# Score masks of a causal attention placed behind the row-maximum products of the same step

## The chip, the cores and the metric

One Trainium2 chip, all 8 cores. Every core runs the same program of one launch, and no core waits for another inside it. The metric is the device time of the slowest core in microseconds (us); the profile page is that of the slowest core, here core 4.

## What is computed

A decoder layer on `x` (4 x 512 x 256): a causal self-attention with 16 heads of 64, a second attention (causal, 16 heads of 16, plus one over a context of 1024 rows), and a feed-forward part with quantised weights and a depthwise convolution. Each is added to its input and normalised. Only the first attention is touched:

```python
q = (x @ Wq).reshape(N, S, HEADS, HEAD_DIM).transpose(0, 2, 1, 3)
k = (x @ Wk).reshape(N, S, HEADS, HEAD_DIM).transpose(0, 2, 1, 3)
logits = jnp.einsum('nhid,nhjd->nhij', q, k) * scale
causal = 1000000000.0 * (jnp.tril(jnp.ones((S, S))) - 1.0)
attn = jax.nn.softmax(logits + causal, axis=-1)
out = jnp.einsum('nhij,nhjd->nhid', attn, v)
```

## The kernel before

The program is written by hand, one instruction list for each engine, tied by semaphores. Nothing reorders instructions of an engine but the hand that wrote them. TensorE works on the first attention from about 50 to 147 us of the span.

**Heads and steps.** The loop runs over 16 heads, and each head n has three steps (n, 0), (n, 1), (n, 2); `score_unit(t)` writes one step. A step first computes transposed scores of its part of the triangle (`score`, L770): pairs of products in fp32 words, L782 and L784, into a bank of `ps_s`, and then adds the causal mask on the diagonal blocks with a product of a bf16 identity and a bf16 mask, L787. The last mask product of a step raises `scored`. ScalarE waits for `scored`, takes the exponential (L1272) and raises `exped`; VectorE (step 0, L1450) or GpSimd (steps 1 and 2, L1844) splits off the low part, and two steps later TensorE multiplies with the values (`weigh`, 20 or 10 products, L811).

**Rows of maxima.** The softmax needs the maximum of each row ahead of its score step. So TensorE also computes the scores of later heads in the other orientation (`row_unit`, L740) into `ps`: products L749, then their masks L752, and then `row_ready` is raised for VectorE's maxima (L1432). Head m has two such units: `row_unit(m, 0)` with products of 512, 384 and 128 columns, `row_unit(m, 1)` with one of 256. `row_unit(n+2, 1)` stands in step (n, 0), `row_unit(n+3, 0)` in step (n, 2). Then `turn_max(n+2)` (L767) transposes the negated maxima, VectorE copies them (L1444), and a small DMA (`max_row`, L635) puts them beside the keys for `score(n+2, 0)`.

**Slots and loads.** Queries and keys of a head sit in one of four slots; head m uses slot m % 4. SyncE (SP) issues the loads in its own fixed order. The first load of the next head for a slot (`load_qk`, two DMAs at L626, 256 KB each, SBUF to SBUF) overwrites what head n's score products read, so SP waits for `scored` of step (n, 2) (L652) before it loads head n+4. `row_unit(n+4, 0)`, which stands in step (n+1, 2), waits for the full count of `loaded` of that slot and for `row_read`. There are 12 such loads, for n = 0 to 11. Behind each, SP waits for `max_kept`, issues `max_row` of head n+2, and then the second part of head n+4 (`load_second`, L630).

**Between.** `between(n, u)` puts other work in the middle of a step: transposes of feed-forward weights in heads 0 and 1, four fp32 products of a projection (L870) in steps (2, 1) to (5, 1), four transposes (L736) in step 1 of heads 6, 7, 10, 11, 14 and 15. The projections make heads 2 to 5 longer than the later ones.

The order of a step on TensorE is set in `score_unit` alone, L904.

Of the kernel before, what the change touches and what calls it, by code (L numbers as in the profile page):

```python
# [32 lines left out]
H = 16  # L33
# [16 lines left out]
WIDE_U, WIDE_R, WIDE_LAG, WIDE_RING = len(WIDE_UNITS), len(WIDE_ROW_UNITS), 2, 4  # L50
# [240 lines left out]
def decoder_layer(nc, a, out):  # L291
    ctx = ExitStack()
    with ctx:
        def sb(name, shape, dt, scope=ctx):
            return scope.enter_context(nc.sbuf_tensor(name, shape, dt))
# [29 lines left out]
        rows = sb("bias_rows", [P, 2, D], F32)  # L325
# [212 lines left out]
        def bank1(n):  # L538
            return (ps_s if n % 4 < 2 else ps_o)[:, n % 2, :]

        def bank2(n):
            return ps[:, n % 4, :]
# [184 lines left out]
        def _(eng):  # L727
# [10 lines left out]


            def row_unit(n, r):  # L740

                s = n % GRP
                if r == 0:
                    eng.wait_ge(loaded[s], (n // GRP + 1) * 32)
                if n * WIDE_R + r > 1:
                    eng.wait_ge(row_read, n * WIDE_R + r - 1)
                for qt, bank, c in WIDE_ROW_UNITS[r]:
                    w = P * (qt + 1)
                    eng.matmul(ps[:, bank, c:c + w], qk1[:, s, 0, qt * P:(qt + 1) * P], qk1[:, s, 1, 0:w],  # L749
                               start=(c == 0), stop=True, skip_group_check=True)  # L750
                for qt, bank, c in WIDE_ROW_UNITS[r]:
                    mm = eng.matmul(ps[:, bank, c + qt * P:c + P * (qt + 1)], identb[:, :], mask_q[:, :],  # L752
                                    start=False, stop=True, skip_group_check=True)
                mm.then_inc(row_ready, 1)

            def turn_max(n):
                eng.wait_ge(maxed, n + 1)
                if n:
                    eng.wait_ge(max_kept, n)

                if n < 4:
                    eng.wait_ge(i_kept, (4, 4, 6, 8)[n])
                elif n - 4 < 2 * (8 - EARLY):
                    eng.wait_ge(p1_dve, 8 + 2 * EARLY + n - 3)
                elif sum(1 for head, _ in WIDE_TURNS if head + 1 < n):
                    eng.wait_ge(y1t_kept, sum(1 for head, _ in WIDE_TURNS if head + 1 < n))
                eng.transpose(ps[0:2 * TT, 3, 0:P], nmx[:, n % GRP, :, :].bitcast(F32).rearrange("p r t -> p (r t)"),  # L767
                              ident[:, :]).then_inc(max_turned, 1)

            def score(n, u):  # L770
                s = n % GRP
                if u == 0:
                    eng.wait_ge(max_rows[s], (n // GRP + 1) * 16)
                    eng.wait_ge(second_loaded[s], (n // GRP + 1) * 16)
                if n * WIDE_U + u > 1:
                    eng.wait_ge(exped, n * WIDE_U + u - 1)
                bank = (n * WIDE_U + u) % 2
                sub = slice(0, WIDE_MAX_ROW + 2)
                for j, c in WIDE_UNITS[u]:
                    q0 = j * P  # L780
                    dst = ps_s[:, bank, c:c + S - q0]
                    eng.matmul(dst, qk1[:, s, 1, q0:q0 + P], qk1[:, s, 0, q0:S], start=(c == 0), stop=False,  # L782
                               skip_group_check=True)
                    eng.matmul(dst, qk2[sub, s, 0, q0:q0 + P], qk2[sub, s, 1, q0:S], start=False, stop=True,  # L784
                               skip_group_check=True)
                for j, c in WIDE_UNITS[u]:
                    mm = eng.matmul(ps_s[:, bank, c:c + P], identb[:, :], mask_k[:, :],  # L787
                                    start=False, stop=True, skip_group_check=True)
                mm.then_inc(scored, 1)
# [33 lines left out]
            for n in range(10):  # L823
                free(own1, n, p1_act, p1_dve)
                bank = bank1(n)
# [48 lines left out]
            for n in range(10, N1):  # L874
                if n in (N1 - 3, N1 - 2):
                    for r in range(WIDE_R):
                        row_unit(n - N1 + 3, r)
                if n == N1 - 1:
                    turn_max(0)
                if 16 <= n < 20:  # L880
                    turn_ffn(n - 16)
                free(own1, n, p1_act, p1_dve)
                project(n, bank1(n))
            turn_max(1)
            row_unit(2, 0)
            eng.wait_ge(p1_dve, 8 + 2 * EARLY)

            def between(n, u):


                k = 2 * n + u - 1
                if u and k < 4:
                    turn_ffn(4 + k)
                elif u == 1 and 2 <= n < 2 + 2 * (8 - EARLY):
                    eng.wait_ge(max_kept, n + 2)
                    project(N1 + n - 2, ps[:, 3, :])
                elif (n, u) in WIDE_TURNS:

                    c = WIDE_TURNS[n, u]
                    eng.wait_ge(stored, 4 * (c // 2) + 4)  # L900
                    eng.wait_ge(max_kept, min(n + 2, H))
                    turn(ps[:, 3, :], lambda t: y1[:, t, c * P:(c + 1) * P]).then_inc(y_turned, 1)

            def score_unit(t):  # L904
                n, u = divmod(t, WIDE_U)
                score(n, u)
                if u == 0 and n + 2 < H:
                    row_unit(n + 2, 1)
                between(n, u)
                if u == 2 and n + 3 < H:  # L910
                    row_unit(n + 3, 0)
                if u == 2 and n + 2 < H:
                    turn_max(n + 2)

            for t in range(WIDE_LAG):
                score_unit(t)
            for t in range(H * WIDE_U):
                if t + WIDE_LAG < H * WIDE_U:
                    score_unit(t + WIDE_LAG)
                weigh(*divmod(t, WIDE_U))  # L920
# [255 lines left out]
            for n in range(N3):  # L1176
# [3 lines left out]
                bank = bank2(n)  # L1180
# [799 lines left out]
```

## Time and profile before

| | us |
|---|---|
| median of 3 runs | 374.33 |
| the runs | 364.42, 374.33, 374.55 |
| the profiled execution | 362.27 |
| its span on the slowest core (core 4) | 360.7 |
| spans of all cores | 355.7 to 360.7 |
| TensorE busy (2523 products) | 313.2, 87% of the span |
| TensorE weight loads busy | 217.2, 60% |
| VectorE, ScalarE, GpSimd busy | 215.0, 153.0, 81.1 |

A time of a row is counted from the start of the span. Products on TensorE are pipelined: the start of one to the start of the next is what one costs, and the durations in the rows overlap. A wait is printed in brackets behind the row that ended it, with what released it. PEld rows are weight loads, which run beside products.

### The profile page before, as it was taken

What the parts mean: (1) busy time and instruction counts of PE and PEld (TensorE: products, weight loads), DVE (VectorE), ACT (ScalarE), POOL (GpSimd) and SP (SyncE); (2) the same over time, 40 slices, a digit from 0 to 9 for tenths busy, and PEclk for the clock granted to TensorE, in tenths of its full rate; (3) what the DMA queues carried; (4) which work ended last, traced back from release to release, by engine and by line L of the source; (5) the groups of instructions that cost most, each with busy time, mean ns of one, the idle gap of its engine ahead of it and who ended that gap; (6) DMA issues with size and microseconds to landing.
All of it is one profiled execution on the core that took longest, in us unless ns stands there. A gap on an engine that the chain in (4) does not pass through costs nothing.

```text
span 360.7 us, 7953 instructions; the slowest of 8 cores (355.7 to 360.7 us)
## 1 busy us (share of the span) xinstructions
PE 313.2 (87%) x2523; PEld 217.2 (60%) x2523; DVE 215.0 (60%) x453; ACT 153.0 (42%) x291; POOL 81.1 (22%) x110
## 2 busy tenths in 40 slices
PE   5869898899998989999887899999999999897262
PEld 4334344776687878877545666866866766544121
DVE  0166967665657754256285787466567272484845
ACT  2234343333243334513321234566567777535630
POOL 2134800312232233890000000110110000006800
PEclk9989999999999999999998999999999999999769
DMA  6868393654567754706232111220430000000000
GB/s 146 260 182 195 63 237 75 134 120 104 128 140 171 155 119 122 231 2 123 62 70 56 42 25 32 57 67 2 89 82 11 2 1 3 0 2 0 0 1 31
DMA packets 21719, 30.14 MB, mean 84 GB/s; under 512 B 6576, under 2 KB 14512, under 8 KB 21680
## 3 DMA queue, kind: packets, MB, share of 16 engines
q1 hardware_dynamic: 21680, 29.63, 35.1%
q8 instruction: 23, 0.38, 0.5%
q14 instruction: 16, 0.13, 0.1%
HBM read 10.39 MB, written 0.26 MB: 30 GB/s over the span
## 4 chain that ended last, share of the span: by engine, by line
PE 68%; DVE 8%; issue 6%; DMA 6%; ACT 4%; DVEq 3%; POOLq 3%; POOL 1%; SPq 1%; ACTq 0%
PE ps_o L1127 8%; PE ps L1102 7%; PE ps_o L811 5%; DMA qk<-qk 4%; PE ps L951 4%; PE ps_s L1058 3%; PE ps_o L870 3%; POOLq L1895 2%; PE ps_s L782 2%; PE ps_o L843 2%; PE ps L749 2%; PE ps L979 2%; PE ps_s L870 2%; PE ps L870 2%; PE ps_s L784 2%
## 5 line engine op out<-in xcount | busy, mean ns | idle before, releaser
L1366 ACT ACTIVATE probs<-ps 128x520 f32<-128x520 f32 (+1 forms) x80 | 50.8, 648 | 47.4 <-PE ps L1102 35.9
L1272 ACT ACTIVATE p_wide<-ps_s 128x512 f32<-128x512 f32 (+1 forms) x48 | 25.3, 527 | 49.5 <-PE ps_s L787 48.7
L1844 POOL TENSOR_TENSOR pl_wide<-p_wide 128x512 f16<-128x512 f32 (+1 forms) x32 | 25.9, 826 | 77.0 <-ACT p_wide L1272 77.0
L1432 DVE TENSOR_REDUCE mx<-ps 128x1 f32<-128x512 f32 (+1 forms) x64 | 28.1, 483 | 13.0 <-PE ps L752 12.9
L1638 DVE TENSOR_REDUCE mx_half<-ps_s 128x1 f32<-128x512 f32 x43 | 28.4, 686 | 8.1 <-PE ps_s L1058 7.8
L811 PE MATMUL ps_o<-v,p_wide 128*128 128x64 bf16 (+1 forms) x480 | 29.7, 193 | 0.3 <-POOL pl_wide L1844 0.3
L1102 PE MATMUL ps<-qpad_c,keys_c 128*128 128x260 f32 x128 | 28.9, 312 | 1.0 <-ACT qpad_c L1338 0.9
L811 PEld LDWEIGHTS ps_o<-v,p_wide 128*128 128x128 bf16 x480 | 26.8, 98 | 3.8 <-issue 2.7
L811 PE MATMUL ps_o<-v,pl_wide 128*128 128x65 bf16 x320 | 28.1, 193 | 0.0
L1102 PEld LDWEIGHTS ps<-qpad_c,keys_c 128*128 128x128 f32 x128 | 21.2, 189 | 9.5 <-issue 7.5
L1127 PE MATMUL ps_o<-probs,vc 128*32 128x260 f32 x256 | 24.1, 393 | 1.0 <-ACT sums L1318 1.0
L782 PE MATMUL ps_s<-qk 128*128 128x512 f32 (+1 forms) x64 | 23.9, 373 | 0.8 <-DMA qk<-nm 0.8
L1134 PE MATMUL ps_o<-w1t,identb 128*128 128x512 bf16 x82 | 20.6, 398 | 0.0
L811 PEld LDWEIGHTS ps_o<-v,pl_wide 128*128 128x128 f16 x320 | 20.6, 97 | 0.0
L1058 PE MATMUL ps_s<-keys_c,qpad_c 128*128 128x512 f32 x43 | 18.0, 437 | 2.7 <-DVE mx_half L1638 1.9
L1894 POOL TENSOR_SCALAR tq<-hpad,convw 128x256 f32<-128x256 f32 x8 | 8.1, 1011 | 54.4 <-DVE hpad L1739 54.4
L749 PE MATMUL ps<-qk 128*128 128x512 f32 (+1 forms) x64 | 17.4, 353 | 3.0 <-DMA qk<-qk 3.0
L784 PE MATMUL ps_s<-qk 98*128 98x512 f32 (+1 forms) x64 | 19.1, 324 | 0.0
L1450 DVE TENSOR_TENSOR pl_wide<-p_wide 128x512 f16<-128x512 f32 x16 | 11.1, 693 | 6.9 <-ACT p_wide L1272 6.8
L1820 POOL TENSOR_TENSOR v<-r,v 128x512 bf16<-128x512 f32 x8 | 9.7, 1208 | 23.8 <-ACT v L1235 23.8
L1638 DVE TENSOR_REDUCE mx_half<-ps_o 128x1 f32<-128x512 f32 x21 | 14.2, 683 | 1.3 <-PE ps_o L1058 1.3
L749 PEld LDWEIGHTS ps<-qk 128*128 128x128 f32 x64 | 11.2, 193 | 5.5 <-issue 4.9
(277 smaller groups left out, 665.2 us busy)
## 6 DMA issues: line engine op xcount, KB each, us to landing
qk<-qk SPq DMA_DIRECT2D x48, 256.0 KB, 3.6
keys_c<-st_ck SPq DMA_DIRECT2D x8, 256.0 KB, 3.7
wv<-in_L_attn_Wv SPq DMA_DIRECT2D x2, 512.0 KB, 8.0
w1n<-in_L_ffn_w SPq DMA_DIRECT2D x1, 1024.0 KB, 10.4
w2n<-in_L_ffn_w SPq DMA_DIRECT2D x1, 1024.0 KB, 6.2
wq<-in_L_attn_Wq SPq DMA_DIRECT2D x1, 1024.0 KB, 5.2
wk<-in_L_attn_Wk SPq DMA_DIRECT2D x1, 1024.0 KB, 6.6
wo<-in_L_attn_Wo SPq DMA_DIRECT2D x1, 1024.0 KB, 7.7
```

The costliest lines, as they stand in the source:

```text
L749: eng.matmul(ps[:, bank, c:c + w], qk1[:, s, 0, qt * P:(qt + 1) * P], qk1[:, s, 1, 0:w], start=(c == 0), stop=True, skip_group_check=True)
L782: eng.matmul(dst, qk1[:, s, 1, q0:q0 + P], qk1[:, s, 0, q0:S], start=(c == 0), stop=False, skip_group_check=True)
L784: eng.matmul(dst, qk2[sub, s, 0, q0:q0 + P], qk2[sub, s, 1, q0:S], start=False, stop=True, skip_group_check=True)
L811: mm = eng.matmul(dst[:, 0:part.shape[1]], lhs, part, start=is_first, stop=is_last, skip_group_check=True)
L1058: mm = eng.matmul(bank, qpad_of(near, p, ab)[:, c0:c1], keys_of(near, p)[:, keys(half * TT, S)], start=True, stop=True)
L1102: mm = eng.matmul(bank[:, ab, c:c + w], keys_of(s.near, s.pair)[:, keys(j)], qpad_of(s.near, s.pair, ab)[:, q0:q0 + w], start=(x == 0), st ...
L1127: mm = eng.matmul(ps_o[V2 * strip:V2 * strip + V2, 0, q0:q0 + w], v, probs[:, s.t % PRING, ab, c:c + w], start=first, stop=last, skip_grou ...
L1272: eng.activation(p_wide[:, t % WIDE_RING, 0:w], ps_s[:, t % 2, 0:w], ACT.Exp, scale=SCALE1)\
L1366: eng.activation(probs[:, s.t % PRING, :, 0:w], score_bank(s)[:, :, 0:w], ACT.Exp, scale=SCALE2)\
L1432: op = eng.tensor_reduce(mx[:, s, qt:qt + 1], ps[:, bank, c:c + P * (qt + 1)], AX.X, ALU.max)
L1638: op = eng.tensor_reduce(mx_half[:, half, at:at + 1], bank, AX.X, ALU.max)
L1844: eng.tensor_tensor(pl_wide[:, s, 0:w], p_wide[:, s, 0:w], upper(p_wide[:, s, 0:w]), ALU.subtract)\
```

## The change

Each of `row_unit` and `score` is cut into its products and its masks. In steps (n, 0) and (n, 2) the order becomes: score products, row products, score masks, row masks. `between` of step (n, 2), which holds work in heads 0 and 1 only, now comes behind the row unit. The instructions are the same ones, with the same operands, and each wait stays ahead of the products that it stood ahead of. The other engines' lists are unchanged.

```diff
             def row_unit(n, r):
+                row_products(n, r)
+                row_masks(n, r)
+
+            def row_products(n, r):
...
+            def row_masks(n, r):
                 for qt, bank, c in WIDE_ROW_UNITS[r]:
...
-            def score(n, u):
+            def score_products(n, u):
...
+            def score_masks(n, u):
+                bank = (n * WIDE_U + u) % 2
                 for j, c in WIDE_UNITS[u]:
...
             def score_unit(t):
                 n, u = divmod(t, WIDE_U)
-                score(n, u)
-                if u == 0 and n + 2 < H:
-                    row_unit(n + 2, 1)
+                score_products(n, u)
+                rows = {0: (n + 2, 1), 2: (n + 3, 0)}.get(u, (H, 0))
+                if rows[0] < H:
+                    row_products(*rows)
+                score_masks(n, u)
+                if rows[0] < H:
+                    row_masks(*rows)
                 between(n, u)
-                if u == 2 and n + 3 < H:
-                    row_unit(n + 3, 0)
                 if u == 2 and n + 2 < H:
                     turn_max(n + 2)
```

TensorE's list around step (n, 2) of a later head, before (L782 and L784 are score products, L787 the score mask, L749 and L752 the row products and masks, `wide_loaded3` the semaphore of the slot's load):

```order
L782 MATMUL ps_s<-qk64 128x256 [waits wide_exped]
L784 MATMUL ps_s<-qk64 128x256
L787 MATMUL ps_s<-mask_k,identb 128x128
L749 MATMUL ps<-qk64 128x512 [waits wide_loaded3,wide_row_read]
L749 MATMUL ps<-qk64 128x384
L749 MATMUL ps<-qk64 128x128
L752 MATMUL ps<-mask_q,identb 128x128 x3
```

The same place after (the same instructions have the lines 789, 791, 797, 753 and 758):

```order
L789 MATMUL ps_s<-qk64 128x256 [waits wide_exped]
L791 MATMUL ps_s<-qk64 128x256
L753 MATMUL ps<-qk64 128x512 [waits wide_loaded3,wide_row_read]
L753 MATMUL ps<-qk64 128x384
L753 MATMUL ps<-qk64 128x128
L797 MATMUL ps_s<-mask_k,identb 128x128
L758 MATMUL ps<-mask_q,identb 128x128 x3
```

The score mask, which raises `scored`, has moved from ahead of the wait for the load to behind it and behind three products.

Step (n, 0) of a later head, before:

```order
L782 MATMUL ps_s<-qk64 128x512 [waits wide_max_rows1,wide_second_loaded1,wide_exped]
L784 MATMUL ps_s<-qk64 128x512
L787 MATMUL ps_s<-mask_k,identb 128x128
L749 MATMUL ps<-qk64 128x256 [waits wide_row_read]
L752 MATMUL ps<-mask_q,identb 128x128
```

and after:

```order
L789 MATMUL ps_s<-qk64 128x512 [waits wide_max_rows1,wide_second_loaded1,wide_exped]
L791 MATMUL ps_s<-qk64 128x512
L753 MATMUL ps<-qk64 128x256 [waits wide_row_read]
L797 MATMUL ps_s<-mask_k,identb 128x128
L758 MATMUL ps<-mask_q,identb 128x128
```

Here the three fp32 products stand together, and the two bf16 masks behind them.

## Rows read from the trace of the kernel before

**Rows 1.** Windows: PE, PEld, DVE, ACT, POOL busy, PEclk, DMA share, GB/s:
```profile
130.00:140.00 10.00, 8.28 (x136) 7.15 (x136) 5.56 (x18) 3.03 (x6) 3.22 (x4) 1.00 0.36 86
```

**Rows 2.** Timeline of PE, step (n, 2): start, length, what, [idle before <-releaser]:
```profile
89.35 0.71 PE L749 MATMUL ps<-qk 128*128 128x512 f32 x3
...
95.97 0.23 PE L787 MATMUL ps_s<-mask_k,identb 128*128 128x128 bf16 x1
96.01 0.71 PE L749 MATMUL ps<-qk 128*128 128x512 f32 x3
96.56 0.34 PE L752 MATMUL ps<-mask_q,identb 128*128 128x128 bf16 x3
...
102.15 0.71 PE L749 MATMUL ps<-qk 128*128 128x512 f32 x3 [0.60 <-DMA qk<-qk]
...
106.95 0.71 PE L749 MATMUL ps<-qk 128*128 128x512 f32 x3
...
111.80 0.70 PE L749 MATMUL ps<-qk 128*128 128x512 f32 x3 [0.24 <-DMA qk<-qk]
...
117.17 0.70 PE L749 MATMUL ps<-qk 128*128 128x512 f32 x3 [0.83 <-DMA qk<-qk]
...
132.75 0.70 PE L749 MATMUL ps<-qk 128*128 128x512 f32 x3 [1.29 <-DMA qk<-qk]
```

**Rows 3.** Waits of SP's queue: us in total, times, longest:
```profile
SPq L652 <- PE ps_s L787: 22.3, 12, 3.0
```

**Rows 4.** Timeline of SP's queue, the loads of `load_qk` (two DMAs a row):
```profile
96.33 1.26 SPq L626 DMA_DIRECT2D qk<-qk  x2
...
101.68 1.26 SPq L626 DMA_DIRECT2D qk<-qk  x2
...
107.28 1.26 SPq L626 DMA_DIRECT2D qk<-qk  x2
...
111.69 1.26 SPq L626 DMA_DIRECT2D qk<-qk  x2
...
127.23 1.26 SPq L626 DMA_DIRECT2D qk<-qk  x2
```

**Rows 5.** Chain that ended last, from 127 to 134 us: start, length, what:
```profile
127.89 4.62 DMA qk<-qk
132.50 0.25 issue
```

**Rows 6.** DMA queues from 107.3 to 111.8 us (packets, MB, share of 16 engines):
```profile
q1 hardware_dynamic: 299, 0.73, 74.2%
```

**Rows 7.** DMA queues from 98.9 to 99.4 us:
```profile
q8 instruction: 1, 0.02, 15.9%
```

**Rows 8.** DMA queues from 105.5 to 106.2 us:
```profile
q8 instruction: 1, 0.02, 12.7%
```

**Rows 9.** DMA queues from 114.2 to 114.8 us:
```profile
q8 instruction: 1, 0.02, 10.0%
```

**Rows 10.** DMA queues from 120.7 to 121.3 us:
```profile
q8 instruction: 1, 0.02, 15.1%
```

**Rows 11.** DMA queues from 128.2 to 129 us:
```profile
q8 instruction: 1, 0.02, 14.1%
```

**Rows 12.** Timeline of PE, step (n, 0) of a later head:
```profile
118.94 0.40 PE L784 MATMUL ps_s<-qk 98*128 98x512 f32 x1
119.18 0.23 PE L787 MATMUL ps_s<-mask_k,identb 128*128 128x128 bf16 x1
...
119.43 0.23 PE L752 MATMUL ps<-mask_q,identb 128*128 128x128 bf16 x1
119.50 0.26 PE L811 MATMUL ps_o<-v,p_wide 128*128 128x65 bf16 x3
```

**Rows 13.** Timeline of PEld, the same step:
```profile
119.19 0.20 PEld L749 LDWEIGHTS ps<-qk 128*128 128x128 f32 x1
```

**Rows 14.** Timeline of PE, the transpose of the maxima in step (2, 2):
```profile
77.17 0.27 PE L767 MATMUL ps<-ident,nmx 128*8 128x128 f32 x1 [0.23 <-DVE qk L1549]
```

## The prediction, made before the changed kernel ran

> **What bounds it now.** I read the windows first: late in the first attention TensorE is busy 8.28 of 10 us, VectorE 5.56, the others less, at a granted clock of 1.00, its upper level of 2.4 GHz [rows 1]. So TensorE sets the pace, and its idle time is what to ask about. The timeline of TensorE at step (n, 2) answers: the row products of four later heads begin 0.60, 0.24, 0.83 and 1.29 us late, each time released by the DMA that loads their slot [rows 2], 2.96 us in all. The waits of SP's queue give the other half: 12 loads wait for the score mask L787 [rows 3], and a load's issue follows that mask's start by 0.36 us (95.97 to 96.33) [rows 2, 4]. So there is a ring over two engines: mask, load, row products. It is slack today because the score mask of step (n, 2) stands ahead of the wait for the load: while TensorE waits for one load, the next is already on its way, and a load has more than a head to land.
>
> **How long a load takes.** From its issue to the row products: 107.28 to 111.80 is 4.52 us; 96.33 to 102.15 is 5.82, 111.69 to 117.17 is 5.48, 127.23 to 132.75 is 5.52 [rows 2, 4]. The chain shows the parts of the last: 4.62 from the end of the first issue to the landing, 0.25 more to the product [rows 5]. The queues tell short from long: while the short one ran, the data queue alone moved bytes [rows 6]; each of the three long ones has an instruction fetch (queue q8, 16 KB) inside it, about 99, 114.5 and 128.5 [rows 7, 9, 11]. The excess over 4.52 is 1.30, 0.96 and 1.00, mean 1.09. My reading is that the share of the load on the DMA engine that also serves the fetch lands that much later. A fetch 3.8 us behind the issue (105.5 against 101.68) cost nothing: the next row products, at 106.95, did not wait [rows 2, 4, 8]. The Trainium skill, "DMA: Bandwidth & Descriptors", section "Why a DMA increments its semaphore by 16 and not by 1", has it that a DMA runs on up to 16 engines which finish independently and counts as landed with the last; the trace agrees so far as one fetch goes with about 1.1 us more.
>
> **What the change takes away.** In step (n, 0), 14 times, the fp32 weight load of the row product (0.20 us from 119.19) has only a short mask product in front of it [rows 12, 13]. From L784 to L811 is 0.56 us. In the new order the fp32 load lies under a 512-column product, which takes 0.24 from L784 to L787; then 256 columns at half of that, 0.12, and two masks at 0.07 each (119.43 to 119.50), together 0.50 [rows 12]. So at least 0.06 is saved, and at most what the mask did not cover of the load, 0.20 - 0.07 = 0.13. I take 0.10, between the two. In step (n, 2), 13 times, the row products' first weight load stands behind a 256-column product and behind another fp32 load, so less of it is covered; I bound the gain by 0 and 0.13 and take nothing: in heads 0 and 1 the feed-forward transposes pass through ScalarE ahead of `turn_max`, in heads 2 to 5 `turn_max` waits for VectorE [rows 14], so what is won in front of them is waited out, and the later heads are bound by the load (below). What counts is step 0 of heads 1 to 5: 5 x 0.10 = 0.5 us. Gains of later heads fall into the wait for the load, that of step (13, 0) into VectorE's maxima behind the last row products.
>
> **What it moves.** The score mask of step (n, 2) now stands behind the wait for the load of head n+3 and behind three products. So `scored` is queued behind that wait, and on it depend ScalarE's exponential and SP's next load. The exponential has time, as its product with the values comes two steps later. The load has none. From the row products' start R the first mask starts 0.55 later (96.01 to 96.56), the issue 0.36 behind it, and the next row products cannot start before the load's 4.52 [rows 2, 4]. The ring closes: a head is no shorter than 0.55 + 0.36 + 4.52 = **5.43 us**, or 6.52 with a fetch. TensorE's own work of a head is less: 106.95 to 111.80 less its wait of 0.24 is 4.61, and 102.15 to 106.95 is 4.80 [rows 2]. In step (n, 0) the row product waits for `row_read` alone, which VectorE has given about a head before, and `scored` comes at most 0.2 later; I cost that at nothing, since the exponential's two steps cover it, and at 0.2 in 14 heads if they did not.
>
> Heads 2 to 5 carry the projections: 89.35 to 96.01 is 6.66 us [rows 2], which covers 6.52. They stay. From head 5 on the ring binds, for seven intervals, from 96.01 to 132.75, now 36.74 us [rows 2]:
>
> - seven at 5.43 are 38.0: **+1.3**
> - fetches. They belong to a place in TensorE's program, so they keep their distance from R. The load's issue moves from about R+0.3 to R+0.9. Three fetches that cost time lay between 1.0 (128.2 against 127.23) and 2.8 us (99.1 against 96.33) behind an issue, the one that did not at 3.8. Against the new issues they lie at 2.0 (98.9 - 96.01 - 0.9), 2.5 (105.5), 1.5 (114.2) and 2.6 (120.7), and the fifth (128.2) at 0.4 [rows 2, 4, 7 to 11]. Four inside: 4 x 1.09 = **+4.4**
> - gained before head 6: **-0.5**
>
> The sum is **+5.2**. After the last row products the work is the same and follows at the same distance, and no core waits for another. The profiled execution took 362.27 with a span of 360.7, so on its own scale 367.5. The median of the runs shown, 374.33, is 12.06 above it, the lowest is 364.42; the change adds the same microseconds wherever a run lies, and I name 374.33 + 5.2 = 379.5.
>
> **Rivals.** (a) *The load lands in time*, and the kernel gets faster. It decides at 4.61 - 0.91 = 3.70 us from issue to product: below that the ring never closes, most of today's 2.96 us of waits stays away too, and 0.06 to 0.13 is saved in 14 heads: from -0.8 to -4.4, I say -2.5, 371.8. Against it: the shortest load with a wait took 4.52 [rows 2, 4].
> The Trainium skill, "DMA: Bandwidth & Descriptors", section "Anatomy of one DMA", fits the time of a DMA issued by GpSimd as 2.0 us plus its bytes at 436 GB/s; for these 512 KB an estimated 3.2 us, by which this rival would come true. The measured 4.52 decides against it.
> (b) *The bare ring*: the new waits shift the fetches, or a fetch's cost hides: 1.3 - 0.5 = +0.8, 375.1. With it goes the case in which nothing measurable changes. Against it: fetches hit three of the seven loads today.
> (c) *More than the ring*, slower by over 2%. All seven loads late: 1.3 + 7 x 1.09 - 0.5 = +8.4, 382.7. For it speaks that data is now in flight where TensorE's program is always at the same place, against it that the rows show five fetches in seven heads. A second wait would cost as much: the small DMA of `max_row` is now issued while the load's data is moving in the same queue, and the scores of head n+2 wait for it; a head is 0.6 to 1.7 us longer, though, which covers about that much lateness. Idle time could also cost clock, but waits up to 1.29 left it at 1.00 [rows 1, 2].
>
> **Chances.** The forecast, with two to six late loads (+3.0 to +7.3), 0.68; (b) and no change 0.12; (a) 0.05; (c) 0.15. A measurement of this kernel can tell about 2%, 7.5 us, from no change. Slower by more is (c) and the edge of the forecast, 0.18. Faster by more comes from no case; I leave 0.02. Within: 0.80. The likeliest case's own range is 377.3 to 381.6 on the median. The range for the time must also hold the spread of the runs shown, since one kernel gave 364.42 and 374.55: from 364.42 with (b), and a little more, 366, to 374.55 + 8.4 = 383.
>
> **What would show it.** In the profile after: idle time in front of the row products (L753), released by the DMA, in seven heads and not four, in sum some 8 us and not 2.96; their starts 5.4 to 6.6 us apart; each load issued 0.9 us behind the row products' start and not 0.3; long loads again with a fetch inside. In step (n, 0) L791 to L821 takes 0.43 to 0.50, not 0.56. The ring is wrong if the row products' waits stay near 3 us, the fetch term if fewer than three loads take over 5 us, the saving if step (n, 0) keeps 0.56, and the whole sum if the time is lost behind the last row products.

## The result, and the profile after

| | before | after |
|---|---|---|
| median of 21 runs | 363.88 us | 367.30 us |
| ratio, 95% interval | | 1.0088 (1.0067 to 1.0109) |
| the profiled execution | 362.27 | 367.30 |
| its span, slowest core | 360.7 (core 4) | 365.8 (core 3) |

The change makes the kernel slower by 0.9%, about 3.2 us (2.4 to 4.0), below the 2% from which on, by the prediction, a measurement tells a change from none. The prediction had said +5.2 us, and named 379.5 because it added them to 374.33, the median of three runs; over 21 runs the kernel before takes 363.88. In some executions, whatever the kernel and two of those three among them, the cores of one die run some per cent longer at a lower granted clock, so every ratio here and below is of the other executions alone, while the medians are of all.

The page before, of core 4: the chain that ended last by engine, and the group of the row products with its idle time and what ended it.

```profile
PE 68%; DVE 8%; issue 6%; DMA 6%; ACT 4%; DVEq 3%; POOLq 3%; POOL 1%; SPq 1%; ACTq 0%
...
L749 PE MATMUL ps<-qk 128*128 128x512 f32 (+1 forms) x64 | 17.4, 353 | 3.0 <-DMA qk<-qk 3.0
```

The page after, of core 3, with the busy row of the engines ahead of the same two:

```profile
PE 314.2 (86%) x2523; PEld 219.4 (60%) x2523; DVE 214.0 (58%) x453; ACT 153.6 (42%) x291; POOL 82.5 (23%) x110
...
PE 61%; DMA 12%; DVE 7%; issue 6%; ACT 5%; DVEq 3%; POOLq 3%; SPq 2%; POOL 1%; ACTq 0%
...
L753 PE MATMUL ps<-qk 128*128 128x512 f32 (+1 forms) x64 | 15.8, 328 | 6.3 <-DMA qk<-qk 6.3
```

TensorE does as much as before (314.2 us against 313.2). What is new is 12% of the chain in a DMA, against 6%, and 6.3 us in front of the row products, against 3.0, all released by the load (0.5 of them early, at the row products of head 1). The timeline of TensorE after, core 3, step (n, 2) from head 5 on, answers to [rows 2]:

```profile
96.36 0.63 PE L753 MATMUL ps<-qk 128*128 128x512 f32 x3
...
102.46 0.70 PE L753 MATMUL ps<-qk 128*128 128x512 f32 x3 [0.66 <-DMA qk<-qk]
103.01 0.23 PE L797 MATMUL ps_s<-mask_k,identb 128*128 128x128 bf16 x1
...
107.92 0.70 PE L753 MATMUL ps<-qk 128*128 128x512 f32 x3 [0.56 <-DMA qk<-qk]
...
113.37 0.70 PE L753 MATMUL ps<-qk 128*128 128x512 f32 x3 [0.95 <-DMA qk<-qk]
...
119.05 0.70 PE L753 MATMUL ps<-qk 128*128 128x512 f32 x3 [1.22 <-DMA qk<-qk]
...
124.57 0.70 PE L753 MATMUL ps<-qk 128*128 128x512 f32 x3 [0.62 <-DMA qk<-qk]
...
129.99 0.70 PE L753 MATMUL ps<-qk 128*128 128x512 f32 x3 [0.50 <-DMA qk<-qk]
...
135.70 0.70 PE L753 MATMUL ps<-qk 128*128 128x512 f32 x3 [1.25 <-DMA qk<-qk]
```

Seven waits in place of four, 5.76 us in all in place of 2.96. The intervals are 6.10, 5.46, 5.45, 5.68, 5.52, 5.42 and 5.71. One round of the ring, in the chain of core 3 after (start, length, what):

```profile
124.57 0.70 PE ps L753 x3
125.28 0.09 PE ps_s L797
125.36 0.02 issue
125.38 0.02 SPq L652
...
125.48 0.61 SPq L626
126.09 0.04 issue
126.13 3.61 DMA qk<-qk
129.74 0.25 issue
129.99 0.70 PE ps L753 x3
```

Three products, the mask, SP's issue, the load, and the products again: 0.91 from the products to the issue and 4.51 from there on, 5.42 us.

The same stretches on all 8 cores (row products' starts, from TensorE's timeline of each core) give the account. "Heads 0 to 5" runs from the row products of head 2, which stand ahead of the loop, and ends at the row products of step (5, 2), "seven intervals" runs from there to those of step (12, 2), where the last load with a wait is used; medians over cores, with the lowest and highest behind:

| us | before | after |
|---|---|---|
| heads 0 to 5 | 37.75 (37.5 to 37.85) | 37.25 (36.97 to 37.46) |
| seven intervals | 36.1 (35.5 to 36.74) | 39.33 (39.02 to 39.49) |
| from there to the last `turn_max` | 5.00 | 5.17 |
| waits for loads in the seven | 1.6 to 2.96, in 3 or 4 | 5.46 to 5.92, in 7 |

-0.5, +3.2 and +0.2 make about +2.9 of the +3.2 us.

### The profile page after: what moved, and what is told of

Read it like the earlier page. It is cut to its first block, busy times and chain, and to the rows that moved or that the text cites. A ratio compares the mean times of both kernels' runs of the same rounds, so it can differ in the third digit from the quotient of the medians.

```text
span 365.8 us, 7953 instructions; the slowest of 8 cores (360.0 to 365.8 us)
## 1 busy us (share of the span) xinstructions
PE 314.2 (86%) x2523; PEld 219.4 (60%) x2523; DVE 214.0 (58%) x453; ACT 153.6 (42%) x291; POOL 82.5 (23%) x110
## 4 chain that ended last, share of the span: by engine, by line
PE 61%; DMA 12%; DVE 7%; issue 6%; ACT 5%; DVEq 3%; POOLq 3%; SPq 2%; POOL 1%; ACTq 0%
DMA qk<-qk 9%; PE ps L1114 8%; PE ps_o L1139 8%; PE ps L963 4%; PE ps_s L1070 3%; PE ps_o L821 3%; DMA wv<-in_L_attn_Wv 2%; POOLq L1907 2%; PE ps_o L853 2%; PE ps L753 2%; PE ps L991 2%; PE ps L880 2%; PE ps_s L1062 2%; PE ps_s L789 2%; PE ps_s L853 1%
## 5 line engine op out<-in xcount | busy, mean ns | idle before, releaser
L821 PE MATMUL ps_o<-v,p_wide 128*128 128x64 bf16 (+1 forms) x480 | 29.7, 193 | 0.3 <-POOL pl_wide L1856 0.3
L821 PEld LDWEIGHTS ps_o<-v,p_wide 128*128 128x128 bf16 x480 | 26.9, 98 | 3.6 <-issue 2.7
L821 PE MATMUL ps_o<-v,pl_wide 128*128 128x65 bf16 x320 | 28.1, 193 | 0.0
L1114 PEld LDWEIGHTS ps<-qpad_c,keys_c 128*128 128x128 f32 x128 | 22.0, 195 | 9.5 <-issue 7.5
L753 PE MATMUL ps<-qk 128*128 128x512 f32 (+1 forms) x64 | 15.8, 328 | 6.3 <-DMA qk<-qk 6.3
L1070 PE MATMUL ps_s<-keys_c,qpad_c 128*128 128x512 f32 x43 | 18.8, 456 | 2.5 <-DVE mx_half L1650 1.7
L821 PEld LDWEIGHTS ps_o<-v,pl_wide 128*128 128x128 f16 x320 | 20.6, 97 | 0.0
L791 PE MATMUL ps_s<-qk 98*128 98x512 f32 (+1 forms) x64 | 19.1, 324 | 0.0
## 6 DMA issues: line engine op xcount, KB each, us to landing
w1n<-in_L_ffn_w SPq DMA_DIRECT2D x1, 1024.0 KB, 12.1
```

The source lines that it names most:

```text
L821: mm = eng.matmul(dst[:, 0:part.shape[1]], lhs, part, start=is_first, stop=is_last, skip_group_check=True)
L1070: mm = eng.matmul(bank, qpad_of(near, p, ab)[:, c0:c1], keys_of(near, p)[:, keys(half * TT, S)], start=True, stop=True)
L1114: mm = eng.matmul(bank[:, ab, c:c + w], keys_of(s.near, s.pair)[:, keys(j)], qpad_of(s.near, s.pair, ab)[:, q0:q0 + w], start=(x == 0), st ...
```

## The experiments

The experiments that were timed ran beside the kernel before on the same chip, and each ratio is against that.

**Which half of the change costs.** Each step's new order was built alone.

```diff
 e1_step0
-                rows = {0: (n + 2, 1), 2: (n + 3, 0)}.get(u, (H, 0))
+                rows = {0: (n + 2, 1)}.get(u, (H, 0))
...
+                if u == 2 and n + 3 < H:
+                    row_unit(n + 3, 0)
 e2_step2
-                rows = {0: (n + 2, 1), 2: (n + 3, 0)}.get(u, (H, 0))
+                rows = {2: (n + 3, 0)}.get(u, (H, 0))
...
+                if u == 0 and n + 2 < H:
+                    row_unit(n + 2, 1)
```

> Only step (n, 0) has the new order; step (n, 2) is as before. Theory A (the ring: in step (n, 2) the score mask, on which the next slot load waits, stands behind the wait for the load of the slot before): the ring is open as before, four or so waits for the load in heads 6 to 12, and the 0.10 us a head of step 0 is won in heads 1 to 5 and partly later: 0.5 to 1.3 us faster than before, ratio 0.9965 to 0.9985. Theory B (the loss is made in step 0, where the exponential's signal comes behind one more product, or by three fp32 products in a row): the loss of about 3 us stays, ratio about 1.008.

> Only step (n, 2) has the new order; step (n, 0) is as before. Theory A: the ring is closed, seven waits, row products 5.4 to 5.7 us apart in heads 6 to 12, and nothing is won in heads 1 to 5: slower than before by 3.2 + 0.5 = 3.7 us, ratio about 1.010, so slower than the change itself. Theory B: no slower than before, ratio 0.999 to 1.001.

Step 0 alone: 364.41 us, ratio 1.0002 (0.9971 to 1.0033). Step 2 alone: 367.40, ratio 1.0078 (1.0044 to 1.0113). Heads 0 to 5 took 37.27 with step 0 and 37.7 with step 2; the seven intervals 35.7 and 39.27 (with step 2 the medians are over cores 0 to 5). So the whole loss is the order of step (n, 2), and the 0.5 us before head 5 are the order of step (n, 0). Two expectations missed: the gain of step 0 is seen in the stage and not in the time, and step 2 alone is not told apart from the change. Step 0 of a later head, timeline of TensorE in the kernel with that order alone, for [rows 12]:

```profile
120.02 0.40 PE L791 MATMUL ps_s<-qk 98*128 98x512 f32 x1
120.26 0.28 PE L753 MATMUL ps<-qk 128*128 128x256 f32 x1
120.39 0.23 PE L797 MATMUL ps_s<-mask_k,identb 128*128 128x128 bf16 x1
120.45 0.22 PE L758 MATMUL ps<-mask_q,identb 128*128 128x128 bf16 x1
```

0.24, 0.13, 0.06 between the starts: the fp32 product runs on without a gap, and the masks follow at their own length.

**Is it the mask behind the wait?** Two experiments take the ring apart from both sides. One keeps the whole change and lets SP wait for the last score product of step (n, 2), which is what it has to wait for, and not for the mask behind it; the same wait was also put into the kernel before. The other leaves TensorE's list of before as it was and makes only the load as late as the change does.

```diff
 e3_read, e4_before_read
+                if u == WIDE_U - 1:
+                    mm.then_inc(slot_read, 1)
...
-                        eng.wait_ge(scored, (g * GRP + i + 1) * WIDE_U)
+                        eng.wait_ge(slot_read, g * GRP + i + 1)
 e5_late_load
-                        eng.wait_ge(scored, (g * GRP + i + 1) * WIDE_U)
+                        eng.wait_ge(row_ready, (g * GRP + i + 3) * WIDE_R + 1)
```

> The change as it is, in both steps, but the slot load no longer waits for the score mask: the last score product of step (n, 2) raises a semaphore of its own, and SP waits for that. Theory A: the load is issued ahead of the wait for the one before, the ring is open with the new order kept: the 3 us come back and the saving of step 0 stays, 0.5 to 1.5 us faster than before, ratio 0.996 to 0.9985; loads issued 0.2 to 0.3 us behind the last score product, waits of 2 to 3 us in sum. Theory B (the order itself, or the exponential's late signal, costs the time): the loss of about 3 us stays, ratio about 1.008.

> The kernel before, with the same semaphore on the last score product for the slot load, so that the load is issued about 0.1 us earlier and nothing else changes. Theory A: the ring was open anyway, 0.1 us in four waits: 0 to 0.4 us faster than before, ratio 0.999 to 1.000. It is the base against which the run with both (the change and this semaphore) shows what the order itself is worth.

> The kernel before, TensorE's list untouched; only SP's load of head n+4 waits for the masks of the row unit of head n+3 instead of the score mask of step (n, 2), so it stands behind the load before it as in the change. Theory A (the ring alone makes the loss): issue about 0.75 to 0.95 us behind the row products' start, seven waits, head 5 to 12 in 39 to 40 us instead of 36.1, and slower than before by 3 to 4 us, ratio 1.008 to 1.011, though no product has moved. Theory B (the order of products or the exponential's late signal): as before, ratio 1.000.

| | us | ratio | seven intervals | waits |
|---|---|---|---|---|
| change, other wait | 363.78 | 1.0013 (0.9988 to 1.0038) | 35.9 | 2.2 to 3.1, 3 or 4 |
| before, other wait | 363.79 | 1.0003 (0.9978 to 1.0029) | 35.8 | 1.3 to 2.3, 2 or 3 |
| before, late load | 366.29 | 1.0108 (1.0075 to 1.0141) | 39.66 | 5.1 to 5.8, 7 |

The late load alone brings the whole loss. TensorE's timeline of that kernel, core 1 (L749 are the row products):

```profile
94.97 0.70 PE L749 MATMUL ps<-qk 128*128 128x512 f32 x3
100.81 0.70 PE L749 MATMUL ps<-qk 128*128 128x512 f32 x3 [0.27 <-DMA qk<-qk]
106.53 0.70 PE L749 MATMUL ps<-qk 128*128 128x512 f32 x3 [0.74 <-DMA qk<-qk]
112.07 0.71 PE L749 MATMUL ps<-qk 128*128 128x512 f32 x3 [0.94 <-DMA qk<-qk]
```

And the other wait takes it all back, with every product and mask where the change put it. This also bounds what the later `scored` costs at ScalarE: no loss is seen, neither in the seven intervals nor in the ratio. The 0.5 to 1.5 us that this kernel was expected to gain on the one before are not seen in the time either. The releases of SP's queue, in the waits of the kernel after, of the change with the other wait, and of before with the late load:

```profile
SPq L652 <- PE ps_s L797: 32.4, 12, 4.1
```
```profile
SPq L653 <- PE ps_s L792: 22.2, 12, 3.6
```
```profile
SPq L652 <- PE ps L752: 33.9, 12, 4.0
```

22.3 before [rows 3], 32.4 after, 22.2 with the other wait.

**Does the load's length carry it?** With half the bytes the load has to land early enough, and the two orders should take the same time. From head 4 on these kernels leave half of each slot unloaded, so their numbers are stale and only their times are read.

```diff
+                    w = S // 2 if g else S
+                    eng.dma_start(to[:, :, 0:w].bitcast(F32), frm[:, :, 0:w].bitcast(F32)).then_inc(loaded[s], 16)
```

> The change with loads of half the bytes: from the second group of heads on both DMAs of a slot load copy only the first 256 of 512 columns, so the attention of heads 4 to 15 works on stale halves. The load from issue to product should fall from 4.5 to about 3.3 us. Theory A: the ring then takes 0.9 + 3.3 = 4.2 us, less than TensorE's own 4.6 to 4.8, so no waits for the load remain, heads 5 to 12 take 32.5 to 33.5 us, and this kernel is 5 to 7 us faster than the change and no slower than the kernel before with half loads. If a loss of 3 us against that one remains, the ring is not the cause.

> The kernel before with the same half loads (heads 4 to 15 work on stale halves). Theory A: its 1.6 to 3 us of waits go, heads 5 to 12 in 33 to 34 us, 2 to 3 us faster than before; the change with half loads is equal or up to 1 us faster than this one. Theory B: the change with half loads stays 3 us slower than this one.

The change with half the load: 361.86 us, 0.9966 (0.9940 to 0.9993); before with half the load: 360.91, 0.9959 (0.9932 to 0.9985). The seven intervals take 34.3 in both, so the difference of 3.2 us is gone, and the two ratios lie inside each other's intervals. The gain against before was expected larger, with no wait left. Two or three are left on each core in the half-load kernel of the change, one or two in that of before (the change, timeline of TensorE, core 5, and the wait's row):

```profile
113.38 0.63 PE L754 MATMUL ps<-qk 128*128 128x512 f32 x3
118.95 0.70 PE L754 MATMUL ps<-qk 128*128 128x512 f32 x3 [0.91 <-DMA qk<-qk]
...
133.66 0.69 PE L754 MATMUL ps<-qk 128*128 128x512 f32 x3 [0.74 <-DMA qk<-qk]
...
PE ps L754 <- DMA qk<-qk: 1.6, 2, 0.9
```

A half load lands about 3.0 us after its issue (2.98 to 3.00 on this core) when no fetch is near, and the two that were waited for had one 1.25 and 0.75 us behind their issue and took 4.48 and 4.05.

**Do the instruction fetches decide which loads are long?** In the change the load issued in head 5 is long on all 8 cores and the others are not, so "a fetch" and "something of this head" fit alike. Extra waits that are already met, 64 or 128, at the head of TensorE's list move the fetches and change nothing of the attention's own order.

```diff
             eng.wait_ge(i_consts, 1)
+            for _ in range(64):
+                eng.wait_ge(i_consts, 1)
             warm_up(3)
```

> The change with 64 more semaphore waits (already fulfilled) at the start of TensorE's list, where it idles for the first input anyway; they only move the places at which the list is fetched. Theory F1 (a fetch costs by its distance from the load's issue: about 0.8 us at 2.5 us, 0.2 at 0.6, nothing at 3.9 or ahead of the issue): the fetches move and with them the late loads; intervals of 5.4 us where none is near 2.5, about 6.2 where one is. Theory F2 (late loads have to do with the head or slot, not with fetches): the pattern over the heads stays, the load issued in head 5 late by 0.8, the others not.

> As the run before with 128 such waits. F1: the late loads sit at other heads again, each with a fetch 1 to 3 us behind its issue; heads 5 to 12 in 38.0 to 42 us depending on how many are hit. F2: the same pattern over the heads as in the change.

With 64 waits (one execution, 371.7 us), core 3, from step (6, 2) on:

```profile
104.72 0.71 PE L753 MATMUL ps<-qk 128*128 128x512 f32 x3
110.26 0.70 PE L753 MATMUL ps<-qk 128*128 128x512 f32 x3 [0.63 <-DMA qk<-qk]
116.56 0.71 PE L753 MATMUL ps<-qk 128*128 128x512 f32 x3 [1.80 <-DMA qk<-qk]
122.00 0.71 PE L753 MATMUL ps<-qk 128*128 128x512 f32 x3 [0.97 <-DMA qk<-qk]
128.26 0.71 PE L753 MATMUL ps<-qk 128*128 128x512 f32 x3 [1.35 <-DMA qk<-qk]
133.68 0.70 PE L753 MATMUL ps<-qk 128*128 128x512 f32 x3 [0.51 <-DMA qk<-qk]
```

Two intervals of 6.30 and 6.26 stand among others of 5.42 to 5.54, for other heads than in the change. The DMA queues of the same core from 113.6 to 114.8 us, inside the load issued at 111.17, which landed 5.14 later:

```profile
q1 hardware_dynamic: 77, 0.24, 97.4%
q8 instruction: 1, 0.02, 4.9%
```

The fetch comes 2.61 us behind the issue; the other long load (122.91) has one 2.58 behind. With 128 waits (one execution, 376.4 us) the only load of core 0 over 5 us is that issued at 100.20, in head 4, with the fetch 2.58 behind and 5.06 to land; that of head 5 took 4.28. On all 8 cores the load of head 4 takes 5.00 to 5.09 there and that of head 5 at most 4.49. The long loads go with the fetches and with no head.

**Is there a version that beats both?** Step 0 in the new order, step 2 as before, and SP waiting for the last score product:

> The new order in step (n, 0) only, and the slot load released by the last score product. By theory A the best of the parts: heads before 5 faster by 0.5 us, heads 5 to 12 in about 35.3 us instead of 36.1, in all 0.8 to 1.3 us faster than before, ratio 0.9965 to 0.998, which may not be told from none.

363.24 us, 1.0002 (0.9985 to 1.0019). In the stage it is the shortest of those that load in full: heads 0 to 5 37.2, seven intervals 35.5, 1.1 less than before in the two together. In the time nothing of it is seen: the interval ends at 0.5 us of gain. Where it goes was not tried. Then the load was given more room: `row_unit(n+3, 0)` was moved behind `turn_max` and the products with the values, and VectorE's maxima of it behind its copy of the turned ones (TensorE's part, against the kernel just measured):

```diff
-                if u == 2 and n + 3 < H:
-                    row_unit(n + 3, 0)
...
                 weigh(*divmod(t, WIDE_U))
+                if t % WIDE_U == 0 and t // WIDE_U + 3 < H:
+                    row_unit(t // WIDE_U + 3, 0)
```

> The new order in step (n, 0), the slot load released by the last score product, and in step (n, 2) the row unit that waits for the load is put behind turn_max and behind the 20 value products of the step, with VectorE copying the maxima of head n+2 ahead of its new row maxima. By theory A the load gets about 0.27 + 0.62 = 0.9 us more time to land in each head: of the 1.7 to 2.9 us of waits in heads 5 to 12 at most those with a fetch keep a few tenths, so heads 5 to 12 take 33.2 to 34 us instead of 36.1, and the kernel is 2 to 3 us faster than before, ratio 0.992 to 0.995. Rival: turn_max now waits for VectorE's maxima, or the maxima come late for the scores of head n+2, and the gain is given back, ratio 0.998 to 1.003.

380.61 us, ratio 1.0447 (1.0398 to 1.0496). The waits of TensorE in that kernel, core 6 (L774 is `turn_max`, L1455 and L1566 are on VectorE):

```profile
PE ps L774 <- DVE nmx L1455: 10.3, 7, 2.2
PE ps L774 <- DVE qk L1566: 3.7, 4, 0.9
...
PE ps L754 <- DMA qk<-qk: 0.7, 1, 0.7
```

The load's wait is all but gone, and `turn_max` waits for the maxima instead: VectorE gets each head's rows later, and TensorE waits for them at a place where it has nothing else. Neither the gain that was expected nor the rival's 0.998 to 1.003 came. These two waits are 14.0 us on core 6, against 1.5 in the kernel of the experiment before.

The granted clock falls too. On core 6 TensorE's timeline shows the same product in the next step at 0.78 instead of 0.48, and the window's granted clock is 0.86, a part of it at the lower level, 1.2 GHz (second fence). But core 3 held the upper level, 2.4 GHz, through its seven intervals (third fence, its PEclk 1.00), and they took 47.06 us there, as long as on any core (46.4 to 47.06), against 35.5 in the kernel of the experiment before; the two waits are 19.0 us on it. So the 16 us are waits, and a core that kept its clock lost as much.

```profile
107.67 0.27 PE L774 MATMUL ps<-ident,nmx 128*8 128x128 f32 x1 [1.73 <-DVE nmx L1455]
...
110.27 0.78 PE L790 MATMUL ps_s<-qk 128*128 128x512 f32 x1
```
```profile
106.00:118.00 12.00, 10.10 (x131) 8.84 (x131) 6.58 (x18) 3.08 (x7) 2.90 (x4) 0.86 0.51 111
```
```profile
99.12:146.18 47.06, 33.90 (x520) 29.67 (x516) 31.80 (x70) 12.92 (x25) 11.26 (x14) 1.00 0.54 117
```

The columns are those of [rows 1].

## Why the prediction missed, and where it held

- **The bound and the ring: held.** The prediction put one round at 0.55 + 0.36 + 4.52 = 5.43. The chain shows 5.42, and intervals without a costly fetch are 5.42 to 5.46. Seven waits were forecast and seven came. Three experiments show that the load's release is the cause: the late load alone brings the loss, the earlier release and the shorter load take it away.
- **The issue behind the products: held.** 0.9 was forecast; 96.36 to 97.19 is 0.83 and 124.57 to 125.48 is 0.91.
- **The step "four inside: 4 x 1.09 = +4.4" failed.** It rested on two statements. The fetches "keep their distance from R": they do not. On core 3 they are at R + 3.3, 4.9, 1.7, 4.8 and 1.5 where the rows of before had them at about R + 3, 3.7, 2.6, 3.7 and 1.5. And the band from 1.0 to 2.8 us behind an issue costs 1.09 each: of the five, one lies in it, at 2.51, and costs 0.8; two at 0.56 and 0.77 cost 0.2 to 0.3, and two near 4 at most 0.1. Over the seven intervals that is 39.33 - 38.0 = +1.3, where the prediction had +4.4. What the fetches follow, if not TensorE's place, is open: with TensorE's list as before and only the load late, the first three are at R + 2.2, 5.0 and 1.6 (core 1), near their places after the change. The prediction also took the starts of the windows in its rows for the times of the fetches: those of [rows 8] and [rows 9] came at 105.85 and 114.45, not at 105.5 and 114.2.
- **The step "seven at 5.43 are 38.0: +1.3" was too small.** The ring's 38.0 is right, its base was not: 36.74 is the slowest core's, and the median of the cores is 36.1, so that the bare ring adds 1.9. A kernel whose heads all take the ring's time loses what made some cores faster before (35.5 to 36.74 before, 39.02 to 39.49 after).
- **"Gained before head 6: -0.5": held**, 37.75 to 37.25, and the first experiment has it with step 0 alone. From L791 to L821 is 0.47 to 0.49 (0.43 to 0.50 forecast). That step 2 gains nothing there held too: 37.7 in the second experiment. It holds for the stage alone; in the time no kernel with this order shows the gain. What the wait of `turn_max` takes over is seen in the waits, after (0.9 and 0.2 in the kernel before, lines L1549 and L1253):

```profile
PE ps L773 <- DVE qk L1561: 1.2, 4, 0.3
PE ps L773 <- ACT w2t L1265: 1.8, 2, 1.0
```

- **The later `scored` costs nothing, and the small DMA of `max_row` costs nothing: held, as far as the ratios tell.** With the other wait both kernels take the same, and the one wait of TensorE for that DMA lies in an early head, 1.1 after and 0.8 before.
- **The waits "in sum some 8 us"**: 5.5 to 5.9, short for the same reason as the fetches.
- **The sum: the mechanism held, its size did not.** +1.9 + 1.3 - 0.5 + 0.2 = +2.9 in the stage, +3.2 (2.4 to 4.0) in the time, where +5.2 was forecast. The rest, 0.3, lies inside the interval.
- **The named time.** Of the 12.2 us between 379.5 and 367.3, 10.4 are the base of 374.33 against 363.88, and 1.8 the sum. The prediction had the profiled execution, 362.27, beside a median 12 us above it, and chose the median; the spans of all cores, 355.7 to 360.7, spoke for the lower. That its other scale, 367.5, lies next to the measured 367.3 is luck: 362.27 lies 1.6 below the median, and the sum was 1.8 too large. The likeliest case's own range, 377.3 to 381.6, did not hold the result; the wider one, 366 to 383, did, and so did its +3.0 to +7.3 on the base.
- **Rival (b)**, the bare ring at +0.8, had the mechanism with too few fetches; the result lies between it and the forecast. Rivals (a) and (c) did not come.

## What to carry to other kernels

A semaphore that releases a buffer belongs on the last instruction that reads the buffer, not on the last of the step: here that makes the order of the products free (1.0013 instead of 1.0088). When a release moves behind a wait, look for the ring: its period is the sum around it, and it turns slack of one head into the same wait in each. A gain of a stage should be taken from all cores and against a base of many runs, or the terms that are right are added to the wrong number.

## What the runs showed of the hardware

- A load of 512 KB between SBUF addresses, as two DMAs of SP's queue, lands 4.24 to 4.31 us after its issue when no fetch is near; one of 256 KB about 3.0. The 1.30 us between them for 256 KB are about 202 GB/s, and leave 1.7 us fixed: an estimate from two sizes, with the small DMA and the second part issued behind each. The Trainium skill, "DMA: Bandwidth & Descriptors", section "Anatomy of one DMA", has 2.0 us and 436 GB/s for DMAs that GpSimd issues; for these the measured line decides, and it is the slope that differs.
- What a fetch costs goes with its distance behind the issue. For the 16 KB fetches of queue q8: about 2.5 us behind, 0.8 us (landing 5.00 to 5.09 in the change), up to 1.4 at 2.5 to 3.1 in the kernel before, with the other wait and with the waits added; 1.1 to 1.3 behind, 0.1 to 1.0; 0.4 to 1.1 behind, 0 to 0.5, where the two issues of SP often take 1.7 to 2.3 us instead of 1.24; near 4 behind or ahead of the issue, 0 to 0.3. A second kind, 8 KB on queue q14 (row below, at 90.70 in the kernel before), costs 0.1 at most, though none falls more than 1.5 behind an issue: that one stands 1.03 behind an issue at 89.67, and the load landed in 4.27. The Trainium skill, "DMA: Bandwidth & Descriptors", section "Queues, rings and completion order", has the DMA engines take turns between queues packet by packet. The long loads agree with that, as a fetch lies inside each; no run shows the single engine, nor why the distance matters.

```profile
q14 instruction: 1, 0.01, 4.5%
```

- 64 and 128 extra waits on TensorE, all already met, went with single executions of 371.7 and 376.4 us, 4 and 9 above the change. They were not hidden in the idle time ahead of the first input, as had been expected: TensorE's row products of head 2 start 5.3 and 12.1 us later (62.2 and 69.0 against 56.9, medians of the cores). The rest of the cause was not looked for.
- Two operations of VectorE on 128 x 4 numbers took 0.99 and 0.49 us in some heads of the last experiment, and 0.17 and 0.16 in others (rows below), as they mostly do in the one before it; nothing here says why.

```profile
105.75 0.99 DVE L1453 TENSOR_SCALAR nmx<-mx 128x4 fp32r<-128x4 f32 x1
106.82 0.49 DVE L1455 SCALAR_TENSOR_TENSOR nmx<-mx,nmx 128x4 fp32r<-128x4 f32 x1
...
113.64 0.17 DVE L1453 TENSOR_SCALAR nmx<-mx 128x4 fp32r<-128x4 f32 x1
```
